# A graph layer and a mixture of experts: the router's weights become the stationary side, the first loads and the first self term are rearranged, and the engines' orders are new

### What is the reference?

```python
def gnn(x, adj, eps, W1, b1, W2, b2):              # W1: 128x256, W2: 256x128
    h = (1.0 + eps) * x + einsum('bnm,bmd->bnd', adj, x)
    return relu(h @ W1 + b1) @ W2 + b2

def moe(tokens, router_w, w1, b1, w2, b2):         # 8192 tokens, w1, w2: 8x128x128
    probs = softmax(tokens @ router_w.T)
    rw, re = top_k(probs, 2);  rw = rw / rw.sum(-1)
    combine = zeros(N, 8).at[arange(N)[:, None], re].set(rw)
    out = tokens
    for e in range(8):
        out = out + combine[:, e:e+1] * (gelu(tokens @ w1[e] + b1[e]) @ w2[e] + b2[e])
    return out

x = x + gnn(layernorm(x), adj, ...)
x = x + moe(layernorm(x), ...)                     # the MoE's own residual is layernorm(x)
```

### What does the change do?

- Router: the eight router weights, high and low parts side by side and repeated to fill 128 columns, are the stationary side, and the low and the high part of z move, 512 columns each. ScalarE copies one block of 32 rows for each of the four token tiles out of the result, and one f32 matmul with `pairs` adds the high and the low row of each expert and turns the logits back to tokens by experts. VectorE then needs one copy where it had a copy and an addition.
- Start: the queue waits for the first x before it issues W1, b2 and the second x. The first group's adjacency is transposed as it was loaded; its self term is added by four matmuls with the diagonal in the aggregation. GpSimd makes only the reciprocal deviation for the first group, ahead of the diagonal, and VectorE normalises with the mean itself.
- The orders of all engines are changed in the opening, the loop and the end. In the loop `logit_transpose(i)` stands behind `aggregate(n)`.

```diff
@@ loads
             sp.dma_start(x_sb[:, 0], rows(group[0], x_rows)).then_inc(x_in[0], 16)
             sp.dma_start(adj_sb[:, 0], rows(group[0], adj_rows)).then_inc(adj_in[0], 16)
+            sp.wait_ge(x_in[0], 16)
             sp.dma_start(W1_sb[:], W1).then_inc(W1_landed, 16)
@@ GpSimd
                 nc.gpsimd.tensor_tensor(ve1[:], mv1[:, :, 1], ln_eps[:], ALU.add).then_inc(ln1_small, 1)
+                if n.k is None and n.c == 0:
+                    pool.wait_ge(ln1_small, 1)
+                    nc.gpsimd.tensor_tensor(rs1[:], ve1[:], half[:], ALU.pow).then_inc(ln1_small, 3)
+                    return
...
+            blocks = ident[:].rearrange("p (t q e) -> p t q e", t=T, e=E)
+            const(nc.gpsimd.tensor_tensor(pairs[:].rearrange("p (t e) -> p t e", t=T), blocks[:, :, 0], blocks[:, :, 1],
+                                          ALU.add))
@@ ScalarE
+            def logit_copy(n):
+
+                if absent(n):
+                    return
+                act.wait_ge(lgT_ps, n.count(1, 1))
+                rows = P // T
+                for t in range(T):
+                    own = slice(t * rows, (t + 1) * rows)
+                    last = nc.scalar.activation(lgT[own, :], bankB[own, t * P:(t + 1) * P], ACT.Copy)
+                last.then_inc(lgT_ready, 1)
@@ VectorE, normalise and logits
-                    last = nc.vector.tensor_scalar(xn[:, n.parity, t, :], x_sb[:, n.parity, t, :], nm1[:, t:t + 1],
-                                                   rs1[:, t:t + 1], ALU.add, ALU.mult)
+                    last = nc.vector.tensor_scalar(xn[:, n.parity, t, :], x_sb[:, n.parity, t, :], mv1[:, t, 0:1],
+                                                   rs1[:, t:t + 1], ALU.subtract, ALU.mult)
...
-                parts = bankB[:, 0:T * 2 * E].rearrange("p (t r e) -> p t r e", t=T, r=2)
-                nc.vector.tensor_copy(lg[:, :, 0:E], parts[:, :, 1, :]).then_inc(lg_copied, 1)
-                dve.wait_ge(lg_copied, n.count(1, 1))
-                nc.vector.tensor_tensor(lg[:, :, 0:E], lg[:, :, 0:E], parts[:, :, 0, :], ALU.add).then_inc(lg_ready, 1)
+                nc.vector.tensor_copy(lg[:, :, 0:E],
+                                      bankB[:, 0:T * E].rearrange("p (t e) -> p t e", t=T)).then_inc(lg_ready, 1)
@@ VectorE, opening
             ln1_stat(group[0])
-            dve.wait_ge(pool_const, DIAG)
-            add_self(nc.vector, dve, group[0])
             normalise(group[0])
...
-            split(rwT_parts[:, 0:E], rwT_parts[:, E:2 * E], rwT[:])
+            copies = rw_wide[:].rearrange("p (u r e) -> p u r e", r=2, e=E)
+            split(copies[:, :, 0], copies[:, :, 1], rwT[:].unsqueeze(1).to_broadcast([P, P // (2 * E), E]))
@@ TensorE, adj_transposes and aggregate
-                pe.wait_ge(self_added, n.count(NC, NC))
+                if n.k is None and n.c == 0:
+                    pe.wait_ge(adj_in[n.parity], n.loads())
+                else:
+                    pe.wait_ge(self_added, n.count(NC, 0))
...
+                own = n.k is None and n.c == 0
+                if own:
+                    pe.wait_ge(pool_const, DIAG)
                 for g in range(GG):
                     for c in range(NC):
                         last = mm(banks_of(n).agg[:, g * N:(g + 1) * N], xn[:, n.parity, g * NC + c, :],
-                                  adjT[:, g, c, :], c == 0, c == NC - 1)
+                                  adjT[:, g, c, :], c == 0, c == NC - 1 and not own)
+                    for c in range(NC if own else 0):
+                        at = g * N + c * P
+                        last = mm(banks_of(n).agg[:, at:at + P], xn[:, n.parity, g * NC + c, :], diag[:], False,
+                                  c == NC - 1)
@@ TensorE, router
-                for t in range(T):
-                    cols = slice(t * P, (t + 1) * P)
-                    at = t * 2 * E
-                    mm(bankB[:, at:at + 2 * E], zT_hi[:, n.parity, cols], rwT_parts[:], True, False)
-                    last = mm(bankB[:, at:at + E], zT_lo[:, n.parity, cols], rwT_parts[:, 0:E], False, True)
-                last.then_inc(lg_ps, 1)
+                mm(bankB[:], rw_wide[:], zT_lo[:, n.parity], True, False)
+                mm(bankB[:], rw_wide[:], zT_hi[:, n.parity], False, True).then_inc(lgT_ps, 1)
+
+            def logit_transpose(n):
+
+                if absent(n):
+                    return
+                pe.wait_ge(lgT_ready, n.count(1, 1))
+                if n.k is None and n.c == 0:
+                    pe.wait_ge(pool_const, CONSTS)
+                mm(bankB[:, 0:T * E], lgT[:], pairs[:], True, True).then_inc(lg_ps, 1)
@@ TensorE, opening
             keep_busy(bankH[1])
             keep_busy(bankH[1])
+            keep_busy(bankH[1], T // 2)
+            adj_transposes(group[0], 0)
+            adj_transposes(group[0], 1)
             pe.wait_ge(small_weights, 16 * 3)
...
-            keep_busy(bankH[1])
-            adj_transposes(group[0], 0)
-            adj_transposes(group[0], 1)
             keep_busy(bankH[1])
             aggregate(group[0])
...
             aggregate(group[1])
-            keep_busy(bankH[1])
+            adj_transposes(group[2], 0)
@@ TensorE, loop
                 router(i)
                 aggregate(n)
+                logit_transpose(i)
+                up(i, 0)
+                down(b, 0)
                 output_transposes(a)
-                down(b, 0)
-                up(i, 0)
                 up(i, 1)
                 ffn1(n, 0)
                 ffn1(n, 1)
                 up(i, 2)
-                down(b, 1)
+                up(i, 3)
+                adj_transposes(f, 0)
                 weight_transpose(i)
                 ffn2(n)
-                adj_transposes(f, 0)
-                up(i, 3)
                 up(i, 4)
+                down(b, 1)
+                up(i, 5)
                 down(b, 2)
-                bias(b)
-                adj_transposes(f, 1)
-                up(i, 5)
                 down(b, 3)
                 up(i, 6)
                 down(b, 4)
+                up(i, 7)
+                bias(b)
                 down(b, 5)
                 z_transposes(n)
-                up(i, 7)
+                adj_transposes(f, 1)
                 down(b, 6)
                 down(b, 7)
@@ ScalarE, loop
+                gelu(b, 6)
                 adjT_copy(n, 0)
                 z_high(i)
+                adjT_copy(n, 1)
                 high(b, 0)
-                adjT_copy(n, 1)
+                gelu(b, 7)
+                logit_copy(i)
                 yT_copy(a)
-                gelu(b, 6)
+                aT_copy(n)
                 high(b, 1)
+                gelu(i, 0)
...
```

More of the change, by code:

```diff
@@ L81, in gnn_moe_block @@
         ident = sb("ident", [P, P])
+        pairs = sb("pairs", [P, T * E])
         diag = sb("diag", [P, P])
@@ L378, in _ @@
             read_rows(group[0], 3)
+            write_row(group[1])
             write_lines(group[0])
-            write_row(group[1])
             read_rows(group[1], 0)
@@ L419, in _ @@
             read_rows(group[14], 2)
+            read_rows(group[14], 3)
             write_lines(group[14])
-            read_rows(group[14], 3)
+            store(group[12], rows(group[12], out_rows))
             write_row(group[15])
             read_rows(group[15], 0)
+            write_lines(group[15])
             read_rows(group[15], 1)
-            store(group[13], rows(group[13], out_rows))
-            write_lines(group[15])
             read_rows(group[15], 2)
             read_rows(group[15], 3)
+            store(group[13], rows(group[13], out_rows))
             store(group[14], rows(group[14], out_rows))
@@ L527, in _ @@
             assert const.n == CLEARED
+            ln1_rstd(group[0])
             pool.wait_ge(eps_landed, 16)
@@ L541, in _ @@
             assert const.n == CONSTS
+            add_self(nc.gpsimd, pool, group[2])
             add_bias(group[1])
@@ L544, in _ @@
             residual(group[0])
-            add_self(nc.gpsimd, pool, group[2])
+            ln2_rstd(group[1])
+            ln1_rstd(group[2])
             add_self(nc.gpsimd, pool, group[3])
             add_bias(group[2])
-            ln2_rstd(group[1])
-            ln1_rstd(group[2])
             gap_first(group[1])
@@ L694, in _ @@
             normalise(group[1])
-            aT_copy(group[1])
             act.wait_ge(w2_landed, 16)
             nc.scalar.activation(w2_hi[:], w2_sb[:], ACT.Copy).then_inc(w_high, 1)
+            aT_copy(group[1])
             hidden_relu(group[1], 0)
@@ L700, in _ @@
             z_high(group[0])
+            adjT_copy(group[2], 0)
+            logit_copy(group[0])
             gelu(group[0], 0)
             gelu(group[0], 1)
+            gelu(group[0], 2)
             gap_tanh(group[0])
-            gelu(group[0], 2)
             gelu(group[0], 3)
-            adjT_copy(group[2], 0)
-            c_whole_copy(group[0])
             adjT_copy(group[2], 1)
```

(123 more changed lines are left out.)

126 lines of the change are left out of this document (53 added, 73 removed).

### What did one profiled run look like?

The page is one execution under the profiler, slowest core; times in us unless marked ns, Lnnn a source line. Parts: engine busy times, 40 slices in busy tenths (PEclk is TensorE's granted clock), DMA queues, the critical chain, the costliest instruction groups (busy, mean ns, idle before and its releaser), DMA issues. The chain is left out here.

```text
span 330.4 us, 6801 instructions
## 1 busy us (share of the span) xinstructions
PE 320.2 (97%) x1719; PEld 264.5 (80%) x1719; DVE 289.2 (88%) x963; ACT 242.2 (73%) x471; POOL 179.1 (54%) x273
## 2 busy tenths in 40 slices
PE   5999999999999999999999999999999999999995
PEld 2668787888888888888888888888888888878685
DVE  2668889999989999998989999898999989979982
ACT  1465788877787878778786888778688777868640
POOL 4639093755829284573919476392837649062200
PEclk9799999999999999999999999999999999999999
DMA  5921519183463817455371836537191744217092
GB/s 160 283 64 46 240 34 327 56 277 112 157 205 88 290 48 240 147 194 175 124 253 37 282 102 194 195 109 248 52 320 52 249 141 165 94 37 262 6 303 54
DMA packets 39946, 53.04 MB, mean 161 GB/s; under 512 B 2506, under 2 KB 31732, under 8 KB 39924
## 3 DMA queue, kind: packets, MB, share of 16 engines
q1 hardware_dynamic: 39696, 52.77, 49.2%
q10 hardware_dynamic: 228, 0.02, 0.1%
HBM read 47.54 MB, written 4.46 MB: 157 GB/s over the span
## 5 line engine op out<-in xcount | busy, mean ns | idle before, releaser
L653 ACT ACTIVATE g_sb<-bankH,mb1T 128x512 f32<-128x512 f32 x128 | 86.4, 687 | 27.4 <-PE bankH L1187 27.0
L987 DVE TENSOR_TENSOR gc<-g_sb,c_bc 128x512 f32<-128x512 f32 x128 | 86.7, 699 | 2.1 <-issue 1.8
L995 DVE TENSOR_TENSOR gc_lo<-gc,gc_hi 128x512 fp32r<-128x512 f32 x120 | 81.5, 698 | 1.9 <-ACT gc_hi L663 1.9
L663 ACT ACTIVATE gc_hi<-gc 128x512 fp32r<-128x512 f32 x120 | 72.9, 631 | 3.1 <-DVE gc L987 1.6
L1187 PE MATMUL bankH<-zT_hi,w_lo 128*128 128x512 f32 x128 | 54.8, 428 | 0.2
L492 POOL TENSOR_TENSOR gap<-top 128x4 f32<-128x4 f32 x14 | 2.9, 210 | 91.3 <-DVE top L930 91.3
L1187 PE MATMUL bankH<-zT_lo,w_hi 128*128 128x512 f32 x128 | 50.5, 395 | 0.0
L1187 PE MATMUL bankH<-zT_hi,w_hi 128*128 128x512 f32 x128 | 50.5, 394 | 0.0
L1187 PE MATMUL bankY<-gc_hi,w_lo 128*128 128x512 f32 x120 | 49.3, 411 | 0.0
L1187 PE MATMUL bankY<-gc_lo,w_hi 128*128 128x512 f32 x120 | 47.4, 395 | 0.0
L1187 PE MATMUL bankY<-gc_hi,w_hi 128*128 128x512 f32 x120 | 47.2, 393 | 0.0
(11 more groups left out here) (147 smaller groups left out, 643.9 us busy)
## 6 DMA issues: line engine op xcount, KB each, us to landing
c_bc<-c_row SPq DMA_DIRECT2D x64, 512.0 KB, 5.7
adj_sb<-in_adj SPq DMA_DIRECT2D x16, 512.0 KB, 7.6
x_sb<-in_x SPq DMA_DIRECT2D x16, 256.0 KB, 6.6
out<-o_sb SPq DMA_DIRECT2D x16, 256.0 KB, 2.3
w_sb<-in_L_ffn_w SPq DMA_DIRECT2D x2, 512.0 KB, 5.8
c_lines<-cT SPq DMA_DIRECT2D x16, 48.0 KB
W_sb<-in_L_gnn_W SPq DMA_DIRECT2D x2, 128.0 KB, 5.5
c_row<-c_whole SPq DMA_DIRECT2D x16, 16.0 KB, 1.4
```

Of the source, the lines that this page charges most:

```text
L653: nc.scalar.activation(g_sb[:, e, :], bankH[e % 2][:], ACT.Gelu, bias=mb1T[:, e:e + 1]).then_inc(g_ready, 1)
L663: nc.scalar.activation(gc_hi[:, e % DEPTH, :], gc[:, e % DEPTH, :], ACT.Copy).then_inc(hi_ready, 1)
L987: nc.vector.tensor_tensor(gc[:, e % DEPTH, :], g_sb[:, e, :], c_bc[:, i.parity, e, :], ALU.mult).then_inc(gc_ready, 1)
L995: nc.vector.tensor_tensor(gc_lo[:, e % DEPTH, :], gc[:, e % DEPTH, :], gc_hi[:, e % DEPTH, :].bitcast(F32), ALU.subtract).then_inc(lo_read ...
```

### How long did it take before?

| | |
|---|---|
| median of three runs | 332.04 us (331.15 to 332.3) |
| the profiled execution, its own time | 332.29 us |
| its span in the profile | 330.4 us |
| TensorE matmul (PE), busy | 320.2 us, 97% |
| TensorE weight load (PEld), busy | 264.5 us, 80% |
| VectorE (DVE), busy | 289.2 us, 88% |
| ScalarE (ACT), busy | 242.2 us, 73% |
| GpSimd (POOL), busy | 179.1 us, 54% |
| mean granted clock of TensorE | 0.994 |
| from 100 to 280 us: PE, DVE, ACT busy | 180.00, 167.95, 143.45 us |
| one iteration (from z_low to z_low on VectorE, 150.35 to 169.49 us) | 19.14 us |
| two 512-column float32r matmuls in a row on PE, start to start (151.37 to 151.60 us) | 0.23 us |
| GpSimd, first group, start of nm to start of rs (6.92 to 7.47 us), and start of nb to start of xn on VectorE (8.64 to 8.88 us) | 0.55 and 0.24 us |
| idle time of PE from 0 to 10 us | 3.7 us |

### Faster or slower?

The kernel now needs 1.6% more time.

The changed kernel is slower: 337.21 us (336.33 to 337.89) beside 332.17 us for the kernel before on the same chip, a ratio of 1.0157 with a 95% interval of 1.0126 to 1.0188. 328.4 us was forecast.

What follows compares the result with a forecast made beforehand. The prediction took the loop to be bound by the spacing of TensorE's instructions. From 332.0 us it took 2.1 for the loop and 1.5 for the start, giving 328.4 us, between 325.6 and 331.6.

Steps and rivals of the forecast that it cites:

- What TensorE saves: In the loop: router and product with the pairs take 0.68 us instead of 0.81, 0.13 a group, 2.1 in 16 groups.
- wider matmuls: In the loop: sixteen 128-column f32 instructions took 1.78 us, 0.11 each; the product with the pairs, two of them, takes 0.22.
- What the start saves: At the start: two waits go and loads come earlier, less 0.9 us for added diagonal matmuls; 1.5 us net.
- two waits that go: At the start: transposes no longer wait for VectorE's addition to the adjacency (6.90 to 8.73), nor xn (8.88) for POOL.
- the diagonal matmuls: In the first group's aggregation: four added matmuls, eight instructions of 0.11 us, give back 0.9 us.
- waits behind the start: In the loop and end: the sum had no wait term; TensorE's instruction spacing alone was taken to bound the loop.
- the later logits at the end: At the end: the logits come later, but the first up projections cover that; 0 us.
- The other side: In the loop: TensorE waits 0.3 us a group for GELU or combine weights, 4.8 against 3.6 gained, 333.2; chance of slower 0.12.

### Why was the prediction wrong?

**The main cause.** The kernel got slower because VectorE's new order in the opening puts the statistics of group 3 ahead of the low part of z of group 1. The statistics reuse a buffer and wait for ScalarE's normalisation of group 2, 2.2 us; TensorE's router of group 1 needs that low part and waits with them, 1.9 us, and then 1.2 us for the copies of the logits. In the second wait, between 37.0 and 37.5 us, TensorE's granted clock fell to 0.50, which is 1.2 of 2.4 GHz, and stayed there until about 43.9 us. From the first group's router to the third's it took 33.72 us instead of 29.33. With those two steps swapped back and nothing else changed the kernel took 333.45 us instead of 337.2, a ratio to the kernel before of 1.0026 (0.9999 to 1.0054). With the waits left and filled with idle matmuls it took 335.05: about 2.2 of the 3.8 us are the clock. By the Trainium skill, page "TensorE: Matmul & The Clock Gate", Part 1, the throttled clock is the state of rest and activity releases it; the traces agree: 1.00 before the two waits, 0.50 after them, and 1.00 all through when they were filled.

**What TensorE saves: right in kind, a little low.** Forecast were 0.13 us a group, 2.1 in all, from 0.81 to 0.68 us. Measured: 0.60, as the product with the pairs takes 0.14 us where 0.22 were taken from wider matmuls. The shortest iterations are 18.84 us where they were 19.06. The Trainium skill, same page, "Back-to-back issue gap", has the spacing of weight load and matmul pairs set by both; the trace before agrees, with 0.10 us for each router matmul of only 8 or 16 columns.

**What the start saves: right in size, in part by luck.** 1.5 us net were forecast, for two waits that go, earlier loads and 0.9 us given back by the diagonal matmuls. The first up projection starts at 26.16 us instead of 27.74, 1.6 less; 0.35 of that is the shorter router, so the start itself saved 1.2. The first aggregation began 2.4 us earlier (9.26 instead of 11.68) and the diagonal matmuls took 0.9, as counted. But then TensorE waited 1.15 us for GpSimd's self addition to group 1's adjacency, which the forecast doesn't have: the transposes of group 1 began only 0.6 us earlier (13.29 instead of 13.87), the second projection 1.2 (16.66 instead of 17.90). In the profile of the kernel before the clock was at 0.50 from about 9.2 to 12.6 us, after the change at 1.00; this isn't shown to be part of the gain, as runs of the kernel before with a mean clock of 0.993 to 0.995 took no longer (331.45 to 332.05 us on one chip) than those with 0.998 to 1.00 (330.81 to 333.42).

**The step that failed: waits behind the start were put at nothing.** The sum had TensorE's spacing and the start in it and no term for a wait: none for the new orders in the opening, none for the longer path to the combine weights in the loop, and 0 for the later logits at the end, "covered" by the first up projections. In their place the runs showed 4.4 us lost in the opening, 3.7 of them by the order of two steps on VectorE, 1.1 us gained in the loop where the spacing alone gives 2.9, and 1.8 us lost at the end. The new order of VectorE was not followed against the waits inside its steps. The other stretches:

- With the new router alone in the old orders the kernel took 347.51 us, 15.5 more than before. An iteration is 19.4 us and more, though TensorE's work is shorter: it starts one up projection 0.3 us late, behind a GELU, in the short iterations, and waits some 0.5 us more for the combine weights in the long ones. So in that placement, the only one run, the two added hops from TensorE to ScalarE and back are not hidden; with the new orders they mostly are, and the saving of TensorE can't be booked without them. The new orders with the old router were not run.
- In the loop the path's slack shrank. Before, GpSimd ended the weights 6.7 to 7.5 us after the router's start and TensorE took them at 7.94; after, they ended at 7.3 to 7.9 in the short iterations, with 8.17 for TensorE, although the self addition, 1.4 us that had stood inside the path, now held it up by only 0.2 to 0.7 us in them. The search for the two maxima started at 3.6 to 3.8 us instead of 1.6 to 2.0. With the new router in the old orders it starts at 2.8 to 3.2, so some 1.2 us of that are the new hops; the rest is VectorE's new order, which has the low part of the next group's aggregation (0.69 us, and up to 0.4 us of waiting for ScalarE ahead of it) in front of them. GpSimd now adds the self term of a later group ahead of the first routing step, so an adjacency that lands late goes straight into the path, and single iterations took 19.2 to 20.0 us. The adjacency's load is issued 13.2 to 14.9 us after the router; before it was 11.8 to 13.4, with one read of combine weights less ahead of it. With the adjacency loaded ahead of x (and the swap in the opening) eleven of twelve iterations took 18.84 to 18.86, and the kernel 330.43 us, ratio 0.9947: the gain that the loop had promised is real, and the late load had eaten it. In the profile of that kernel the start is 1.5 us shorter than before the change, the stretch to the third group's router 0.6 longer, the loop 2.9 shorter and the end 1.8 longer.
- At the end the stretch behind the last router is 1.8 us longer. Of that 1.0 us lies ahead of the transpose of the last combine weights, 7.83 us after the router instead of 6.84. Putting the store of group 13 back to its place won 0.7 us there and nothing that the whole time shows (336.88 us). The end is explained in part only.

**The other side was named with the wrong place and size.** It had TensorE waiting 0.3 us in each of 16 groups for a GELU or the combine weights, 333.2 us. With the new router alone in the old orders that wait is there, at 0.3 us for a GELU in each short iteration. In the changed kernel such waits come in some iterations only; most of the loss was one event of the opening, and the clock made it larger.

### What carries over to other kernels?

A step that takes work from the bound engine but adds hops between engines is priced by the slack of the path it lengthens: read when its last step ends against when the bound engine takes it (here 0.4 to 1.2 us of room, on a path whose first step then came 2 us later), and do so before booking the saving. When in-order queues are re-ordered, look for each moved step at every wait inside it, buffer reuse too, and at what now stands behind it; "issue" in a row can be such a wait. A wait on TensorE early in a kernel may cost twice, by itself and by the clock; filling it or splitting it is a cheap test of which part is which.

### What did the runs show of the hardware?

- Two waits of 1.9 and 1.2 us stood with 0.7 us of work between them, and in the second the clock fell to the half; in a wait of 1.2 us alone, with full work ahead of it, it stayed at 1.00.
- Some of VectorE's two-input operations ran slower beside GpSimd's large ones. In the changed kernel GpSimd's self addition lies from 101.45 to 102.92 us, and in VectorE's timeline the low part of one product takes 1.23 us instead of 0.68:

```profile
102.23 1.23 DVE L1019 TENSOR_TENSOR gc_lo<-gc,gc_hi 128x512 fp32r<-128x512 f32 x1
103.39 0.68 DVE L1028 TENSOR_TENSOR o_sb<-bankO,res 128x512 f32<-128x512 f32 x1
```

  Over the whole kernel the mean of that operation went from 698 to 720 ns. The comparison behind the maxima (`first_e`, only 128x32) went from 191 to 419 ns: after the change it took 0.33 to 0.79 us in each iteration in which the self addition ran beside it, and 0.19 us in the others of the loop. The Trainium skill, page "GPSIMD Engine Reference", "Key points", names contention between the two engines for operations with two SBUF inputs; the row agrees, but no run here isolated it.
- By the program the load of a group waits for GpSimd, and GpSimd's self addition waits for the load. Late iterations came in runs and took several to settle, which fits this but was not isolated: 20.04, 19.59, 19.34, 19.31, 18.99 us in a row in the changed kernel with the store of group 13 put back.
